# A front phase pipelined one group deeper, and half of a step's 32-bit exponentials kept in the scores' bank

**Profiler page.** The page is one execution under the profiler, slowest core; times in us unless marked ns, Lnnn a source line. Parts: engine busy times, 40 slices in busy tenths (PEclk is TensorE's granted clock), DMA queues, the critical chain, the costliest instruction groups (busy, mean ns, idle before and its releaser), DMA issues. The chain is left out here.

```text
span 5307.6 us, 136730 instructions
## 1 busy us (share of the span) xinstructions
PE 4553.6 (86%) x49113; PEld 2974.9 (56%) x49113; DVE 3816.8 (72%) x7312; ACT 3757.8 (71%) x5816; POOL 2427.9 (46%) x3042
## 2 busy tenths in 40 slices
PE   6589979996865668879857799999999999999997
PEld 4366656663532346656635366656665666656666
DVE  5489986663124569954346788888888888888883
ACT  5489974441215779967625499989998999989993
POOL 4423323330002333333327366666666666666664
PEclk9799989998777789989969799999999999999999
DMA  4645631116255546632257401010101001010106
GB/s 142 180 112 131 133 92 48 52 54 176 48 155 170 154 131 139 141 79 80 68 159 235 92 4 37 4 38 4 37 4 31 10 7 32 5 37 5 36 5 196
DMA packets 561499, 433.02 MB, mean 82 GB/s; under 512 B 226587, under 2 KB 542109, under 8 KB 549533
## 3 DMA queue, kind: packets, MB, share of 16 engines
q1 hardware_dynamic: 550173, 411.97, 30.0%
q10 hardware_dynamic: 11008, 16.78, 0.9%
HBM read 268.91 MB, written 159.74 MB: 81 GB/s over the span
## 5 line engine op out<-in xcount | busy, mean ns | idle before, releaser
L618 POOL TENSOR_TENSOR ga_p_lo<-ga_p,ga_p_hi 128x512 f16<-128x512 f32 x1281 | 1459.7, 1156 | 813.6 <-DVE ga_p_lo L779 755.2
L760 DVE TENSOR_REDUCE ga_part_max<-ga_mx 128x1 f32<-128x512 f32 x2096 | 1379.0, 686 | 179.8 <-PE ga_mx L634 168.2
L729 ACT ACTIVATE ga_p<-ga_st 128x1024 f32<-128x1024 f32 x1027 | 1051.2, 1024 | 251.1 <-PE ga_st L652 189.6
L732 ACT ACTIVATE ga_p_hi<-ga_st 128x1024 f16<-128x1024 f32 x1026 | 1045.7, 1019 | 2.8 <-issue 0.9
L634 PE MATMUL ga_mx<-ga_k_hh,ga_q_hl 128*128 128x512 f16 x2096 | 807.5, 386 | 80.2 <-DVE ga_part_max L760 44.4
L670 PE MATMUL ga_o_ps<-ga_v,ga_p_hi 128*128 128x65 f16 x8192 | 859.0, 193 | 7.5 <-issue 7.5
L672 PE MATMUL ga_o_ps<-ga_v,ga_p_hi 128*128 128x64 f16 x8192 | 861.0, 195 | 0.0
L674 PE MATMUL ga_o_ps<-ga_v,ga_p_lo 128*128 128x65 f16 x8192 | 856.3, 192 | 0.0
L670 PEld LDWEIGHTS ga_o_ps<-ga_v,ga_p_hi 128*128 128x128 f16 x8192 | 760.9, 96 | 95.6 <-issue 12.0
L672 PEld LDWEIGHTS ga_o_ps<-ga_v,ga_p_hi 128*128 128x128 f16 x8192 | 759.9, 97 | 63.2 <-issue 9.1
L650 PE MATMUL ga_st<-ga_q_hl,ga_k_hh 128*128 (+1 forms) x2054 | 780.4, 380 | 12.4 <-issue 11.2
(11 more groups left out here) (236 smaller groups left out, 8594.5 us busy)
## 6 DMA issues: line engine op xcount, KB each, us to landing
qk_local<-f_qks SPq DMA_DIRECT2D x128, 256.0 KB, 3.4
l_q<-qk_local SPq DMA_DIRECT2D x128, 256.0 KB, 5.3
l_k<-qk_local SPq DMA_DIRECT2D x128, 256.0 KB, 7.8
v_local<-f_vs SPq DMA_DIRECT2D x32, 520.0 KB, 3.3
att_local<-l_o SPq DMA_DIRECT2D x64, 256.0 KB
t_a<-att_local SPq DMA_DIRECT2D x32, 512.0 KB
x<-t_y SPq DMA_DIRECT2D x128, 128.0 KB
f_x<-x SPq DMA_DIRECT2D x32, 512.0 KB, 4.8
```

The source lines that it names most:

```text
L618: pool.tensor_tensor(p_lo[kp % RING][:, h, :], p32[kp % RING][:, h, :], p_hi[kp % RING][:, h, :], ALU.subtract).then_inc(low_pool, 1)
L729: act.activation(p32[kp % RING][:, :, :], st[kp % ST][:, :, :], ACT.Exp, scale=exp_scale)
L732: act.activation(p_hi[kp % RING][:, :, :], st[kp % ST][:, :, :], ACT.Exp, scale=exp_scale).then_inc(exp_done, 1)
L760: dve.tensor_reduce(part_max[:, k // KC, part:part + 1], mx[x][:, :], AX.X, ALU.max).then_inc(mx_read, 1)
```

**Starting point.**

| what | value |
|---|---|
| time, median of 3 | 5311.52 us |
| profiled execution | 5309.38 us, its span 5307.6 us |
| TensorE (PE) busy | 4553.6 us, 86% |
| VectorE (DVE) busy | 3816.8 us, 72% |
| ScalarE (ACT) busy | 3757.8 us, 71% |
| GpSimd (POOL) busy | 2427.9 us, 46% |
| window 8 to 250 us, first front phase | PE 160.25, DVE 129.75, ACT 119.14, POOL 105.65 of 242 us; granted clock 0.84 |
| window 1640 to 1900 us, second front phase | PE 170.79, DVE 148.09, ACT 199.10, POOL 105.98 of 260 us; granted clock 0.80 |
| window 2728 to 2920 us, third front phase | PE 149.34, DVE 127.33, ACT 98.05, POOL 135.41 of 192 us; granted clock 0.90 |
| window 3000 to 5100 us, global attention | PE 2034.13, DVE 1839.20, ACT 1901.66, POOL 1386.67 of 2100 us; granted clock 1.00 |

**Task.**

```python
xn = _group_norm(x, gn_scale, gn_bias)
qkv = jnp.einsum('bhwc,cd->bhwd', xn, w_qkv)
...
atten = jnp.einsum('bihd,bjhd->bijh', q, k) * scale
atten = jax.nn.softmax(atten, axis=2)
res = jnp.einsum('bijh,bjhd->bihd', atten, v)
...
res = jnp.einsum('bhwc,cd->bhwd', res, w_out) + b_out
return res + xn
```

**Patch.** In a front phase the norm of group g + 2 begins ahead of the projections' end of group g: the input has three buffers for two, VectorE and ScalarE do parts of three groups in turn, GpSimd makes the low part of the next group's transposed input behind the current group's results, and the loops are written out. A quarter of the value windows and the second head's loads for local attention are no longer made ahead in the front phase.

In global attention ScalarE takes the 16-bit exponential first and the 32-bit one after it. In three steps of four the 32-bit one is two instructions of 512 columns: half 0 goes to p32 as before, half 1 is written back into the scores' bank, from which VectorE subtracts. VectorE's subtraction and GpSimd's no longer wait for each other. TensorE writes half 0 of a score buffer when half 0 of its former contents has been through both exponentials (first_done), and half 1 when VectorE has subtracted (low_dve).

```diff
+    XB = 3
...
+            def turned_low(g):
+                for c in range(CH):
+                    pool.wait_ge(xt_ready, CH * g + c + 1 + START)
+                    pool.tensor_tensor(xT_lo[g % 2][:, c, :], xT[g % 2][:, c, :], xT_hi[g % 2][:, c, :],
+                                       ALU.subtract).then_inc(xt_lo, 1)
+
+            turned_low(0)
+            for g in range(GROUPS):
+                for m in range(QK_UNITS):
+                    pool.wait_ge(qk_hi, QK_UNITS * g + m + 1)
+                    pool.tensor_tensor(qks[g % 2][:, m, 1, :], lin[:, m, :], qks[g % 2][:, m, 0, :],
+                                       ALU.subtract).then_inc(qk_lo, 1)
+                if g + 1 < GROUPS:
+                    turned_low(g + 1)
...
+            root_part(0)
+            log_part(0)
+            copy_in(0)
+            root_part(1)
+            for g in range(GROUPS):
+                if g + 1 < GROUPS:
+                    log_part(g + 1)
+                split(g)
+                if g + 2 < GROUPS:
+                    root_part(g + 2)
+                if g + 1 < GROUPS:
+                    copy_in(g + 1)
...
-            norm(0, 0)
+            norm_begin(0)
             dve.wait_ge(w_in, 16)
             dve.tensor_scalar(w_hi[:, :, :], w[:, :, :], WEIGHT_SCALE, None, ALU.mult).then_inc(w_split, 1)
+            norm_sum(0)
             dve.wait_ge(w_split, 1)
             dve.scalar_tensor_tensor(w_lo[:, :, :], w[:, :, :], WEIGHT_SCALE, w_hi[:, :, :],
                                      ALU.mult, ALU.subtract).then_inc(w_split, 1)
-            for i, u, more in groups(dve):
-                if more:
-                    norm(i + u, 1 - u)
-                split(i, u)
+            norm_end(0)
+            norm_begin(1)
+            norm_sum(1)
+            for g in range(GROUPS):
+                if g > 0:
+                    split(g - 1)
+                if g + 1 < GROUPS:
+                    norm_end(g + 1)
+                if g + 2 < GROUPS:
+                    norm_begin(g + 2)
+                    norm_sum(g + 2)
+            split(GROUPS - 1)
...
@@ -551,6 +572,8 @@
         first_loaded = ph.sem("first_loaded")
         head_loaded = ph.sems("head_loaded", 2)
         st_ready = ph.sem("st_ready")
+        high_done = ph.sem("high_done")
+        first_done = ph.sem("first_done")
         exp_done = ph.sem("exp_done")
         low_dve = ph.sem("low_dve")
         low_pool = ph.sem("low_pool")
@@ -611,9 +634,7 @@
         def _(pool):
             pool.sem_inc(low_pool, LOW_START)
             def low(j, kp):
-                pool.wait_ge(exp_done, j * KP + kp + 1 + ST)
-
-                pool.wait_ge(low_dve, j * D_LOWS + (lows(kp - 1)[0] if kp else 0) + LOW_START)
+                pool.wait_ge(first_done, j * KP + kp + 1 + ST)
                 for h in by_pool(kp):
                     pool.tensor_tensor(p_lo[kp % RING][:, h, :], p32[kp % RING][:, h, :],
                                        p_hi[kp % RING][:, h, :], ALU.subtract).then_inc(low_pool, 1)
@@ -642,10 +663,15 @@
                                      start=(tq == 0), stop=(tq == QT - 1), skip_group_check=True)
                 last.then_inc(rows_ready, 1)
 
-            def score_half(base, kp, h, u, q0):
+            def score_half(j, kp, h, u, q0):
+
+                before = (kp - ST) % KP
                 if h == 0:
-
-                    pe.wait_ge(exp_done, base + kp + 1)
+                    pe.wait_ge(first_done, j * KP + kp + 1)
+                elif by_dve(before):
+                    pe.wait_ge(low_dve, j * D_LOWS + lows(before)[0] - (D_LOWS if kp < ST else 0) + LOW_START)
+                else:
+                    pe.wait_ge(first_done, j * KP + kp + 1)
                 keys = slice((2 * kp + h) * P, (2 * kp + h + 1) * P)
                 pe.matmul(st[kp % ST][:, h, :], k_hh[u][:, keys], q_hl[u][:, bass.ds(q0, GT)],
                           start=True, stop=False)
@@ -680,11 +706,11 @@
                 for kp in range(KP):
                     n, k = unit_of(kp)
                     if kp + AHEAD < KP:
-                        next_scores = (j * KP, kp + AHEAD), (u, qb * GT)
+                        next_scores = (j, kp + AHEAD), (u, qb * GT)
                     else:
                         if kp + AHEAD == KP:
                             pe.wait_ge(q_ready, j + 2)
-                        next_scores = ((j + 1) * KP, kp + AHEAD - KP), ahead[0]
+                        next_scores = (j + 1, kp + AHEAD - KP), ahead[0]
                     for h in range(2):
                         score_half(*next_scores[0], h, *next_scores[1])
                         max_half((j + n) * UNITS, k, h, *ahead[n - 1])
@@ -717,34 +743,40 @@
 
         @block.scalar
         def _(act):
-            act.sem_inc(exp_done, ST)
+            act.sem_inc(first_done, ST)
             act.wait_ge(consts_in, 16)
             act.activation(id16[:, :], idf[:, :], ACT.Copy).then_inc(consts, 1)
             act.preload_act_table(ACT.Exp)
             act.sem_inc(sums_out, FREE)
 
-            def whole(base, kp):
-
-                act.wait_ge(st_ready, base + kp + 1)
-                act.activation(p32[kp % RING][:, :, :], st[kp % ST][:, :, :], ACT.Exp, scale=exp_scale)
-
-            def high(kp):
+            def high(j, kp):
+
+                act.wait_ge(st_ready, j * KP + kp + 1)
                 act.activation(p_hi[kp % RING][:, :, :], st[kp % ST][:, :, :], ACT.Exp,
-                               scale=exp_scale).then_inc(exp_done, 1)
+                               scale=exp_scale).then_inc(high_done, 1)
+
+            def whole(j, kp):
+                both, scores = p32[kp % RING], st[kp % ST]
+                if by_dve(kp % KP):
+                    act.activation(both[:, 0, :], scores[:, 0, :], ACT.Exp, scale=exp_scale).then_inc(first_done, 1)
+                    act.wait_ge(high_done, j * KP + kp + 1)
+                    act.activation(scores[:, 1, :], scores[:, 1, :], ACT.Exp, scale=exp_scale).then_inc(exp_done, 1)
+                else:
+                    act.activation(both[:, :, :], scores[:, :, :], ACT.Exp, scale=exp_scale).then_inc(first_done, 1)
 
             for kp in range(LEAD):
+                high(0, kp)
                 whole(0, kp)
-                high(kp)
-            whole(0, LEAD)
             for j in blocks_of(act):
                 for kp in range(LEAD, KP + LEAD):
-                    high(kp)
-                    whole(j * KP, kp + 1)
-
-                act.wait_ge(block_done, j + 1)
-                act.wait_ge(block_out, j + FREE)
-                act.activation(o_sum[:, :, :], o_ps[:, 0:QT * (hd + 1)].rearrange("p (t f) -> p t f", f=hd + 1),
-                               ACT.Copy).then_inc(sums_out, 1)
+                    high(j, kp)
+                    if kp == KP + LEAD - 1:
+
+                        act.wait_ge(block_done, j + 1)
+                        act.wait_ge(block_out, j + FREE)
+                        act.activation(o_sum[:, :, :], o_ps[:, 0:QT * (hd + 1)].rearrange("p (t f) -> p t f", f=hd + 1),
+                                       ACT.Copy).then_inc(sums_out, 1)
+                    whole(j, kp)
 
         @block.vector
         def _(dve):
...
@@ -771,12 +803,9 @@
                 dve.tensor_copy(q_hm[u][hd:P, bass.ds(q0, GT)], row_ps[hd:P, :]).then_inc(q_ready, 1)
 
             def low(j, kp):
-                d, p = lows(kp)
                 for h in by_dve(kp):
-                    dve.wait_ge(exp_done, j * KP + kp + 1 + ST)
-
-                    dve.wait_ge(low_pool, j * P_LOWS + p + LOW_START)
-                    dve.tensor_tensor(p_lo[kp % RING][:, h, :], p32[kp % RING][:, h, :], p_hi[kp % RING][:, h, :],
+                    dve.wait_ge(exp_done, j * D_LOWS + lows(kp)[0])
+                    dve.tensor_tensor(p_lo[kp % RING][:, h, :], st[kp % ST][:, h, :], p_hi[kp % RING][:, h, :],
                                       ALU.subtract).then_inc(low_dve, 1)
 
             def attend(a, j, u, qb, u_next, q_next):
@@ -816,10 +845,10 @@
                     reduce_half(0, k, x)
             max_to_cols(0, Chain(dve, dve_steps, 0))
             rows_to_q(0, 0, 0)
+            low(0, 0)
             for k in range(EARLY):
                 for x in range(2):
                     reduce_half(UNITS, k, x)
-            low(0, 0)
             with dve.Fori(0, HEADS // 2) as a:
                 for u in range(2):
                     with dve.Fori(0, QB - 1) as qb:
...
+    THERE = PATCHES * 3 // 4
...
@@ -908,8 +938,8 @@
 
     def made(self):
 
-        return (self.head_loads(0) + self.head_loads(1)
-                + [self.window_load(self.vwin0, 0, 0, t, ch) for t in range(PATCHES) for ch in range(self.NC)])
+        return (self.head_loads(0)
+                + [self.window_load(self.vwin0, 0, 0, t, ch) for t in range(self.THERE) for ch in range(self.NC)])
 
 
 def local_attention_phase(nc, name, held, out, scale):
...
+            for t in range(held.THERE, PATCHES):
```

(127 more changed lines are left out.)

25 lines of the change are left out of this document (5 added, 20 removed).

**After the run.** Change in run time: +21.2%.

The changed kernel takes 6443.04 us (median of four runs, 6431.59 to 6450.55) against 5311.12 us (also of four). The ratio is 1.2124, with a 95% interval of 1.2097 to 1.2152: it is 21% slower.

What follows compares the result with a forecast made beforehand. It took attention steps, bound by TensorE and ScalarE together before, to be bound by a closed TensorE-VectorE chain in three of four: 5,311 + 1,055 - 75 = about 6,290 us, range 6,130 to 6,500.

Steps and rivals of the forecast that it cites:

- the chain that the prediction named: Global attention, three steps of four: TensorE's half-1 write waits for VectorE's subtraction, behind reduce half 0 and maximum product; 3.59 us.
- A long step of 3.59 us: Global attention, three steps of four: score halves, maximum products, reduce, subtraction, semaphores and values in turn, nothing overlapping, 3.59 us.
- a short one of 2.05: Global attention, the fourth step, without a VectorE subtraction, keeps about 2.05 us.
- a mean of 3.2: Global attention: the mean step is 3.2 us, 1.03 more than the 2.17 before.
- ScalarE's extra instruction stays hidden: Global attention: two exponential halves for one whole stay hidden under the 3.2 us step.
- 1,055 us more in attention: Global attention: 1.03 us more per step over 1,024 steps, about 1,055 us more.
- A lower clock would add some 200 us: Above the sum: a lower clock for a TensorE idling a third of the time would add some 200 us.
- 80 us saved in the front phases: Three front phases: the deeper pipeline saves 80 us in all, an estimate.
- the 61 us that ScalarE left there: Second front phase: ScalarE is busy 199.10 of 260 us, so at most 61 us can go.
- A few given back to later loads: Local attention: loads moved there give back a few of the 80 us, leaving 75 in the sum.
- Ending the alternation of VectorE and GpSimd: Global attention: taking the alternation away is worth little, as TensorE and ScalarE together bound the step.

**Why the prediction was right.**

The main cause of the measured outcome, 6443.04 us for 5311.12, is the chain that the prediction named. A step of attention scores one pair of key tiles in two halves, and with each half TensorE issues one product from which VectorE reduces row maxima (a maximum product). The changed kernel lets TensorE write half 1 of a score buffer only after VectorE's subtraction, VectorE does that subtraction behind the reduction of a maximum product, and TensorE issues that product just ahead of half 1. In three steps of four the three wait for each other in turn. TensorE waited 1064.4 us for the subtraction; with nothing changed but VectorE's order, the subtraction ahead of the reduction, that wait was 72.9 us and the kernel took 5381.71 us for 6443.04. With the release taken off VectorE instead, half 1 of the exponential in its SBUF tile p32 again, it took 5366.75 us.

*A long step of 3.59 us, the sum of the chain's links, in three of four; a short one of 2.05, without a VectorE subtraction; a mean of 3.2.* Right. A turn of the chain measured 3.58 us (3600.60 to 3604.18 us) and four steps 12.80 us, 3.20 each, which leaves 2.06 for the short one; the prediction gave no rows for its 2.05. The links could be summed from the trace before because no engine's work changed its length: the reduction still 0.69 us, the subtraction 0.68, the scores and values as they were.

*ScalarE's extra instruction stays hidden.* Right. The two halves take 591 and 604 ns (medians) and start 0.48 us apart, and the two kernels without the chain, the order changed or the release moved, contain the same halves and are 1,060 to 1,080 us faster.

*1,055 us more in attention.* Too small: 1236 us. What failed is that the prediction took the mean step for the whole phase, 1,024 x 3.2 us; the end of a block of 16 steps was not priced. Sixteen steps of 3.20 us are 51.2 us, and a block took 53.82. ScalarE copies a block's sums between the two exponentials of a step now, and that copy waits for the block's last values. In the changed kernel's timeline (start us, duration us) this is

```profile
3044.79 0.39 PE L676 MATMUL ga_st<-ga_q_hl,ga_k_hh 128*128 x1 [1.39 <-DVE ga_p_lo L808]
...
3046.67 0.59 ACT L761 ACTIVATE ga_p<-ga_st 128x512 f32<-128x512 f32 x1
...
3047.40 0.39 PE L676 MATMUL ga_st<-ga_q_hl,ga_k_hh 128*128 x1 [1.05 <-ACT ga_p L761]
...
3049.60 0.61 PE L676 MATMUL ga_st<-ga_q_hl,ga_k_hh 128*128 x1 [1.38 <-DVE ga_p_lo L808]
...
3052.19 0.62 PE L676 MATMUL ga_st<-ga_q_hl,ga_k_hh 128*128 x1
...
3054.79 0.39 PE L676 MATMUL ga_st<-ga_q_hl,ga_k_hh 128*128 x1 [1.38 <-DVE ga_p_lo L808]
```

From one half 1 to the next a long step takes 3.58 us. The turn that holds the copy took 4.81 (3044.79 to 3049.60), with a wait of 1.05 us for the exponential behind the copy, and the next one 5.19 (3049.60 to 3054.79), in which matmuls took 0.62 us for 0.38: together 2.8 us more. The mean over the blocks is 2.6, about 170 us over 64. The two parts can be told apart, because the second does not come in every block. At the block end before this one the turn with the copy took the same 4.81 us (2992.18 to 2996.99) and the next one 3.58, at a granted clock of 1.00. So of the 63 blocks between the first and the last copy, 20 kept 1.00 and took 52.6 us in the mean, 1.4 above sixteen steps; the other 43 had a stretch at 0.50 and took 54.4. With the copy moved behind the exponential the kernel took 6458.36 us, because the wait went over to VectorE and the clock stood at 0.50 for longer (290 us in all for 164); why longer stays open.

*A lower clock would add some 200 us.* The prediction gave no working for the 200. The lower clock came, but only at blocks' ends: each of the 43 stretches begins 2.6 to 4.0 us behind the start of a copy of the sums. By the blocks with and without it (54.4 and 52.6 us, 43 times) it cost under 80 us. In windows of the timeline shown last (us; PE, PEld, DVE, ACT, POOL busy; granted clock; DMA) the clock reads

```profile
3046.40:3049.60 3.20, 0.82 (x3) 0.29 (x4) 1.89 (x4) 3.20 (x6) 1.71 (x2) 1.00 0.00 0
3049.60:3053.00 3.40, 3.40 (x29) 2.04 (x30) 0.69 (x1) 2.00 (x3) 1.12 (x2) 0.50 0.00 0
3053.00:3055.00 2.00, 0.62 (x3) 0.11 (x2) 1.29 (x2) 0.00 (x0) 1.95 (x2) 0.99 0.00 0
```

TensorE was busy 0.82 of 3.20 us, and then worked 3.40 us at 0.50, which is 1.2 GHz for 2.4. In the ordinary long steps it idled 1.38 us in 3.58 and kept its 2.4 GHz (granted clock 1.00 from 2993.8 to 3046.4 us); over attention the clock was 0.97 (2880 to 6320 us), for 1.00 before. The Trainium skill, "TensorE: Matmul & The Clock Gate", section "What's actually happening", states that the array's clock follows how busy it has been and has these two levels; the rows agree.

*80 us saved in the front phases.* The deeper pipeline did save, and the size was too small: attention begins 107 us earlier in the traces, and 110 us by the run that had the new front phases with the old attention (5199.24 for 5308.99 us). From the first to the last norm output the first front phase took 196.8 us for 231.2, the second 202.2 for 251.7, the third 174.5 for 182.4. These make 92 us of the 107, and the second phase's 49.5 stay under the 61 us that ScalarE left there; the other 15 us fall between and behind the phases and were not traced to a cause. The first phase is the least steady: 178 to 200 us in the other five profiles of the same front phases. *A few given back to later loads* was not seen, as the stretches between the phases became shorter, not longer.

The two misses, 181 us more in attention and about 30 us more saved in front, make 6443 us of the 6,290 predicted. The range went up to 6,500 with the clock named as the reason; that an unpriced block end fell into that room is luck in part.

*Ending the alternation of VectorE and GpSimd, which before waited for each other's subtraction, is worth little there.* Not tested by itself, and it hides a detail. With both of VectorE's operands in SBUF and no alternation, its subtraction took 987 to 998 ns and GpSimd's 1240 to 1252, for 690 and 1156 with the alternation. With one operand in the scores' bank they took 681 and 1163, and 682 and 1166 with the chain opened by VectorE's order. The Trainium skill, "SBUF — State Buffer", section "Who interferes with whom", states that a VectorE tensor_tensor with both inputs in SBUF contends with GpSimd's reads; these rows agree. So the write into the bank does buy an undisturbed subtraction beside a free GpSimd, but it bought no time in these runs: with the chain opened the kernel took 5381.71 us with the write and 5366.75 without it. The order it was put into costs 1061 us, which the change of VectorE's order alone gave back.

What stays open: with the subtraction ahead of the reduction the kernel still took 5381.71 us, 182 us above the new front phases with the old attention. A block there keeps 2.7 us more than before. The copy's place is a part where half 1 goes to p32: two exponentials later, as before the change, it made 5329.68 us of 5366.75. The rest of the causes were not separated.

**What to carry to other kernels.**

When a buffer's release is handed to another engine, walk that engine's program order back from the release: if anything ahead of it waits for an instruction that the waiting engine issues shortly before, the two run in turn, and the step is the sum of their links however idle both look. Such a sum can be taken from the trace before the change, link by link, and here it held to 0.01 us. Price the ends of loops apart from their steps, and the clock there too: here 64 block ends made some 170 us that the step's sum did not hold.

**What the runs showed of the hardware.**

The second of two ScalarE exponentials of 512 columns took 604 ns (median) when it was written back into the PSUM bank that it reads, and 605 when it went to SBUF; the first, from PSUM to SBUF, took 591 and 592. So where the result goes made no difference here. The second half starts 0.48 us behind the first, and what follows it 0.51 us later (3046.67, 3047.15 and 3047.66 us): 0.99 us together, against 0.92 from a whole one of 1,024 columns to what follows it (3599.20 to 3600.12 us before).

TensorE idled 1.38 us in each long step of 3.58 us at a granted clock of 1.00, and stood at 0.50 at the block end shown above, after a stretch of 3.20 us with 0.82 us of work. Of 63 block ends 43 were followed by such a stretch, and 20 were not.
